# Edge features and normed rows scattered to their places when they are made, in a four-layer graph network

### What is the reference?

```python
edge_index = jnp.stack([src, dst])
x = _layernorm(x + _L0_gnn_ref(x, edge_index, ...))                 # attention, 4 heads
x = _layernorm(x + _L1_gnn_ref(x, edge_index, edge_attr_64, ...))   # attention, 8 heads, edge features
x = _layernorm(x + _L2_gnn_ref(x, ..., edge_index))                 # three hops; here dst = edge_index[0]
x = _layernorm(x + _L3_gnn_ref(x, edge_index, ...))                 # three hops, messages weighted
# layer 1, scores:
a_edge = jnp.einsum('ehc,hc->eh', (edge_attr @ W_e).reshape(-1, HEADS, C), att_edge)
alpha = jax.nn.leaky_relu(a_src[src] + a_dst[dst] + a_edge, NEG_SLOPE)
# layer 2, one hop:
agg = jax.ops.segment_sum(h[src], dst, num_segments=n) / deg
h = jax.nn.relu(agg @ W_agg[l] + h @ W_self[l] + b_hid[l])
```

### What does the change do?

In the sort, the features are loaded in edge order, and each edge's 64 features are scattered by Pool to the edge's rank in a new table EA; layer 1 then reads them by SP's queue in line. In layer 1, Pool scatters each normed row to its place of X2s as well, beside the store to X2; layer 2's first hop reads its own rows from X2s in line, and the gathers from X2 and the stores of X2s go away. `gathered` is now true of layer 3's first hop alone.

```diff
@@ prepare
+        keyU, rankU = sb("keyU", [R, TILES], U32), sb("rankU", [R, TILES], U32)
+        feat = sb("feat", [R, TILES, 64])
+        s_feat, s_rank, s_ranked = sem("s_feat"), sem("s_rank"), sem("s_ranked")
-        seq, zero = sb("seq", [TILES, 2, R]), sb("zero", [2, 1])
+        seq, zero = inF, sb("zero", [2, 1])
@@ prepare, sync
             load_weights(e, K, A, W, *tables)
+            e.dma_start(feat[:], A["edge_attr_64"].rearrange("(t p) d -> p t d", p=R)).then_inc(s_feat, 16)
...
+            e.wait_ge(s_ranked, 16 * TILES)
@@ prepare, gpsimd
             e.tensor_tensor(dinv[:], deg[:], half[:], ALU.pow).then_inc(s_dinv, 1)
+            e.wait_ge(s_feat, 16)
+            e.wait_ge(s_rank, 1)
+            for t in range(TILES):
+                e.indirect_dma_start(S["EA"], bass.IndirectOffsetOnAxis(ap=rankU[:, t:t + 1], axis=0),
+                                     feat[:, t, :], None).then_inc(s_ranked, 16)
@@ prepare, vector
             e.tensor_tensor(rank[:], first[:], tie[:], ALU.add)
+            e.drain()
+            e.tensor_copy(rankU[:], rank[:, 0, :]).then_inc(s_rank, 1)
@@ layers01
+    placed = [sum(16 * J for c in range(2 * half, r + 1) if c % YS == r % YS) for r in range(ROWS)]
...
         def y_free(e, r):
             if r >= YS:
                 e.wait_ge(s_st[r % YS], stored[r - YS])
+            if r - YS >= 2 * half:
+                e.wait_ge(s_place[r % YS], placed[r - YS])
@@ layers01, sync
                     move(e, ow[s % 2], rows_of(S["X1"], s % half), s_x1[s % 2])
+                    if s == half:
+                        e.wait_ge(s_free, 2 * half)
+                    move(e, ea[s % 2], rows_of(S["EA"], s % half), s_ea[s % 2])
             for i in range(YS):
                 e.wait_ge(s_st[i], max(stored[r] for r in range(ROWS) if r % YS == i))
+                e.wait_ge(s_place[i], max(placed[r] for r in range(ROWS) if r % YS == i))
@@ layers01, gpsimd
-                if s is not None and s >= 2:
+                if s is not None and 2 <= s < half:
                     e.wait_ge(s_Tm, score_use(s - 2) + 1)
                     if s < half:
                         fetch(A["x"], K["dstU0"], s, ie[s % 2], ow[s % 2], s_ie[s % 2], s // 2, s_ow[s % 2])
-                    else:
-                        e.wait_ge(s_free, 2 * half)
-                        fetch(A["edge_attr_64"], K["ordU"], s % half, ie[s % 2], ea[s % 2], s_ie[s % 2], s // 2,
-                              s_ea[s % 2])
+
+                r2 = row_in.get(k - 2)
+                if r2 is not None and layer(r2) == 1:
+                    i = r2 % YS
+                    e.tensor_copy(ib2[i][:], K["ownA" if msg(r2) else "ownB"][:, r2 % half * J:(r2 % half + 1) * J])\
+                        .then_inc(s_ib2[i], 1)
+                    e.wait_ge(s_ib2[i], placed[r2] // (16 * J))
+                    e.wait_ge(s_nrm, r2 + 1)
+                    for j in range(J):
+                        e.indirect_dma_start(S["X2s"], bass.IndirectOffsetOnAxis(ap=ib2[i][:, j:j + 1], axis=0),
+                                             y[i][:, j, :], None).then_inc(s_place[i], 16)
@@ layers01, tensor
-                        e.wait_ge(s_ea[s % 2], 16 * J * (s % half // 2 + 1))
+                        e.wait_ge(s_ea[s % 2], 32 * (s % half // 2 + 1))
@@ layers23
     def gathered(k):
-        return kind(k) in ((2, 0), (3, 0))
+        return kind(k) == (3, 0)
@@ layers23, sync
-                    e.wait_ge(s_st[hop_ago(n) % 2], stored[hop_ago(n)])
-                    src = {(2, 1): S["H"][1], (2, 2): S["H"][2], (3, 1): S["G"], (3, 2): S["Z"]}[kind(n)]
+                    if kind(n) != (2, 0):
+                        e.wait_ge(s_st[hop_ago(n) % 2], stored[hop_ago(n)])
+                    src = {(2, 0): S["X2s"], (2, 1): S["H"][1], (2, 2): S["H"][2], (3, 1): S["G"], (3, 2): S["Z"]}[kind(n)]
                     move(e, rows(ow[n % 3], n), rows_of(src, row(n)), s_line[n % 3])
...
-                    move(e, rows_of(S["X2s"] if kind(n) == (2, 0) else S["X3s"], row(n)), rows(ow[n % 3], n),
-                         s_swap[n % 3])
+                    move(e, rows_of(S["X3s"], row(n)), rows(ow[n % 3], n), s_swap[n % 3])
...
-                    c = hop_ago(hop_ago(n))
-                    e.wait_ge(s_swap[c % 3], swapped[c])
+                    if kind(n) == (3, 2):
+                        c = hop_ago(hop_ago(n))
+                        e.wait_ge(s_swap[c % 3], swapped[c])
@@ layers23, gpsimd
-                    if kind(n) == (3, 0):
-                        hop_stored(e, n)
-                    fetch(S["X2"] if kind(n) == (2, 0) else S["X3"], K["ownB" if steps[n][2] else "ownA"],
+                    hop_stored(e, n)
+                    fetch(S["X3"], K["ownB" if steps[n][2] else "ownA"],
@@ build
+        EA=scratch("EA", [E, 64]),
```

More of the change, by code:

```diff
@@ L589, in prepare @@
         hiB, loB = sb("hiB", [R, 2, TILES], BF16), sb("loB", [R, 2, TILES], BF16)
-        keyU = sb("keyU", [R, TILES], U32)
+        keyU, rankU = sb("keyU", [R, TILES], U32), sb("rankU", [R, TILES], U32)
+        feat = sb("feat", [R, TILES, 64])
+        s_feat, s_rank, s_ranked = sem("s_feat"), sem("s_rank"), sem("s_ranked")
         count, countB = sb("count", [R, LO]), sb("countB", [R, LO], BF16)
@@ L1216, in layers01 @@
         s_ow, s_x1, s_ie, s_ea = ([sem(f"{n}{i}") for i in range(2)] for n in ("s_ow", "s_x1", "s_ie", "s_ea"))
-        s_st = [sem(f"s_st{i}") for i in range(YS)]
+        s_st, s_place, s_ib2 = ([sem(f"{n}{i}") for i in range(YS)] for n in ("s_st", "s_place", "s_ib2"))
+        ib2 = [sb(f"ib2{i}", [R, J], U32) for i in range(YS)]
         s_seg, s_sg, s_bv, s_Tm, s_To, s_V, s_q, s_k, s_v, s_al, s_pr, s_ea_, s_ed = (sem(n) for n in (
```

### Where does the old version spend its time?

How to read it: one execution, slowest core, us unless ns; L and a number is a source line. 1 busy time by engine, 2 the same in 40 slices (tenths; PEclk the granted TensorE clock), 3 DMA queues, 4 the chain that set the end, 5 groups by cost and what they waited for, 6 DMA issues and landing times. The chain is left out here.

```text
span 3624.9 us, 37769 instructions
## 1 busy us (share of the span) xinstructions
PE 2902.6 (80%) x11517; PEld 1961.3 (54%) x11517; DVE 2053.9 (57%) x4835; ACT 987.6 (27%) x1795; POOL 1987.6 (55%) x2044
## 2 busy tenths in 40 slices
PE   5685999999999969776785747888978999999321
PEld 4463565566655546564683436776644565656211
DVE  8975666677667314689328934554552540255355
ACT  0051222222222213264220122223333333222221
POOL 1505677777777545565851267543767631042586
PEclk9997999999999979887675568999998999999655
DMA  4001111111111122223431267664748655254453
GB/s 139 2 2 27 25 32 33 32 32 34 34 34 29 29 61 53 63 70 103 116 86 34 63 178 186 169 176 133 171 120 236 187 163 133 66 135 103 123 125 87
DMA packets 305766, 328.71 MB, mean 91 GB/s; under 512 B 99797, under 2 KB 254460, under 8 KB 304978
## 3 DMA queue, kind: packets, MB, share of 16 engines
q0 software_dynamic: 117120, 115.20, 13.4%
q1 hardware_dynamic: 114432, 129.69, 13.3%
q10 hardware_dynamic: 74060, 81.94, 7.6%
HBM read 197.20 MB, written 123.30 MB: 88 GB/s over the span
## 5 line engine op out<-in xcount | busy, mean ns | idle before, releaser
L55 PE MATMUL l_ring<-l_owT,k_W 128*128 128x500 f32 x640 | 281.4, 599 | 11.1 <-DVE l_owT L2267 11.1
L318 PE MATMUL dense_ring<-dense_g,k_W 128*128 128x500 f32 x640 | 271.5, 582 | 0.0
L2253 DVE TENSOR_TENSOR_SCAN l_agg<-l_seg,l_carry,l_ring 128x500 f32<-128x500 bf16 x140 | 167.0, 1240 | 151.5 <-PE l_ring L2094 142.2
L2094 PE MATMUL l_ring<-k_ident,l_ms 125*128 125x125 f32 x560 | 87.8, 312 | 198.0 <-DVE l_ms L2240 193.3
L2015 POOL DMA_INDIRECT l_ow<-X,l_io x160 | 203.7, 1273 | 50.3 <-issue 35.3
L55 PEld LDWEIGHTS l_ring<-l_owT,k_W 128*128 128x128 f32 x640 | 123.6, 196 | 155.5 <-issue 142.3
L384 ACT ACTIVATE dense_g<-dense_ring,k_b 128x500 f32<-128x500 f32 x160 | 108.3, 677 | 345.5 <-PE dense_ring L318 345.1
L2177 ACT ACTIVATE l_owT<-l_ring 128x500 f32<-128x500 f32 x180 | 94.7, 584 | 383.3 <-PE l_ring L2082 379.1
L318 PEld LDWEIGHTS dense_ring<-dense_g,k_W 128*128 128x128 f32 x640 | 121.6, 190 | 139.0 <-issue 138.0
L2094 PEld LDWEIGHTS l_ring<-k_ident,l_ms 125*128 125x128 f32 x560 | 74.8, 162 | 217.7 <-DVE l_ms L2240 203.3
L2082 PE MATMUL l_ring<-k_ident,l_ow 125*128 125x125 f32 x880 | 122.4, 289 | 78.6 <-DMA l_ow<-X,l_io 75.6
(11 more groups left out here) (454 smaller groups left out, 7268.0 us busy)
## 6 DMA issues: line engine op xcount, KB each, us to landing
X<-l_y ACTq DMA_DIRECT2D x40, 448.0 KB
H<-l_y ACTq DMA_DIRECT2D x40, 448.0 KB
l_ow<-H SPq DMA_DIRECT2D x40, 448.0 KB
G<-l_y ACTq DMA_DIRECT2D x20, 896.0 KB
l_ow<-G SPq DMA_DIRECT2D x20, 896.0 KB
l_own<-X SPq DMA_DIRECT2D x20, 448.0 KB
X2s<-l_ow SPq DMA_DIRECT2D x20, 448.0 KB
l_res<-X2s SPq DMA_DIRECT2D x20, 448.0 KB
```

Of the source, the lines that this page charges most:

```text
L55: mm = e.matmul(out, w[:, k, m * P:(m + 1) * P], xT[:, k, :], start=first and k == 0, stop=last and k == blocks - 1)
L318: mm = e.matmul(ring[:, slot[n], 0:C], wt[:, k, m * P:(m + 1) * P], xin[:, k, :], start=k == 0, stop=k == nb - 1)
L2094: mm = e.transpose(bank((n, "m", b))[:, j * R:(j + 1) * R], rows(ms[q % 3], n)[:, j, b * P:(b + 1) * P], K["ident"][0:R, 0:R])
L2253: e.tensor_tensor_scan(a[:, b, :], sg[:, c * C:(c + 1) * C], bank((n, "m", b))[:, 0:C], carry[:, b:b + 1], ALU.mult, ALU.add).then_inc(s_e ...
```

### How long did it take before?

| | |
|---|---|
| median of 3 runs | 3617.32 us |
| the profiled execution | 3626.61 us, its span 3624.9 us |
| mean granted clock of TensorE | 0.868 of full speed |
| PE busy | 2902.6 us (80%) |
| DVE busy | 2053.9 us (57%) |
| Pool busy | 1987.6 us (55%) |
| ACT busy | 987.6 us (27%) |
| indirect transfers of own rows in layers 2 and 3 (`l_ow<-X,l_io`) | 160, each 1.21 us of Pool, 0.3 us between two |
| `dinv`, Pool's last operation in the sort | starts at 146.9 us, takes 13.2 us |
| Pool's wait from there to its next operation | 111.2 us |
| scatters to the output, issue to landing | 3.8 us |

### What did the forecast say?

It took DVE as the bound in layer 1's last ten rows and counted PE's waits in layer 2's first hop. Terms 8 - 9 + 8 + 24 gave 31 us faster, about 3586 us, 8 times in 10 between 3562 and 3612.

### What happened to the run time?

Faster: a run takes 0.64% less time than it did.

The changed kernel took 3601.01 us, the median of 6 runs (3596.85 to 3601.76), against 3620.1 us for the kernel before in the same series (3612.6 to 3625.44): a ratio of 0.9936, 95% interval 0.9919 to 0.9953. The profiled execution of the changed kernel has a span of 3595.9 us and a mean granted clock of 0.870 (before: 3624.9 us and 0.868).

The account below looks back on a forecast made before the run.

Parts of the forecast that it names:

- The hop's gain: Layer 2's first hop: 24 us back of PE's 34.5 us of waits for own rows and weighted messages.
- PE start 8 us sooner after the boundary: Start of layer 2's first hop: own rows by line let PE start about 8 us sooner.
- The boundary of the layers: End of layer 1: four scatters follow the last norm's scale, so the boundary comes 9 us later.
- The first term: End of layer 1: about 3 us of delay, the last four scatters standing behind those of the row before.
- The sort: Sort: forty scatters, some 60 us, fit into Pool's 111.2 us of idle time; no effect expected.
- Layer 1's scores: Layer 1's scores: 40 gathers leave Pool, about 40 scatters come in, load unchanged; gain of 8 us.
- The strongest way to the other side: Layer 1's 20 rows: Pool, waiting for ACT's normed row, loses its lead, 2 us each; chance of slower 0.10.
- the bad case: Whole kernel, if Pool loses its lead in layer 1's 20 rows: 40 us, giving 3627 us.

### Why the prediction held, and where its terms missed

The forecast was 31 us faster, 3586 us within 3562 to 3612; measured was 3601.0 us, 19 us faster by the medians and 23 by the ratio. The place of the gain was right and its size too small; two losses were missed or mis-sized. That the sum came out so near is in part luck: in the profiled executions the first hop won 58 us where the forecast had 32 (24 us less waiting, 8 us of earlier start), and against that stand 15 us in the sort, put at nothing, 14 us at the boundary of the layers, put at 9, 10 us of later start of layer 2's first tile, put at 8 us of gain, and a gain in layer 1's scores that was not there, put at 8.

**Main cause.** Layer 2's first hop was bound by Pool's issue of indirect gathers: 4 of them for a tile's own rows, 1.2 us each and 0.3 us between, on an engine that also had to gather the messages: while the ten tiles of own rows were worked on, Pool was busy for 69.6 of 86 us and had 0.3 us gaps for most of the rest. With the 80 gathers gone, the stretch from layer 1's last norm to the last aggregated product of layer 2 (its second hop's) fell from 413.3 to 368.5 us, and to 369.0 and 369.7 us in two other kernels with the same code there. With the gathers put back on Pool and only the 20 stores of the gathered tiles left out, it was 419.7 us and the kernel took 3647.3 us; with the gathers gone and a store of every tile put back, 382.8 us and 3610.9 us. So the gathers are worth the gain, and the 10 MB of stores are worth nothing while Pool binds and 14 us of the stretch when it does not.

**The hop's gain.** The forecast took 34.5 us of PE's waits, for own rows and for weighted messages, and expected 24 of them back. The term was too small because it summed waits only, and took two thirds of them. In the first hop the gain is 58 us, 61.6 us with the second. PE's idle time in the first hop fell by 35.5 us, and of those two waits 0.3 us are left; the other 22.5 us are PE doing the same instructions in less time, at a granted clock of 0.93 and 1.00 instead of 0.80 and 0.88, which rose as the gaps closed. The forecast also had PE start 8 us sooner after the boundary, since own rows come by line. This step failed and went the other way: the first tile came 24 us after the start of the block, 14 before. The line loads stand behind two loads of 1.25 MB on the same queue, while Pool's gathers had run beside them. Moving those two loads behind the first three tiles brought the first tile 11 us forward, and the time stayed (3604.5 us): the first aggregated product came no earlier. The share of the DMA engines was 0.83 to 1.06 in the first 37 us of that block, which fits a bound by bytes; it was not tested by taking bytes away.

**The boundary of the layers.** The forecast had it 9 us later: 3 us because the last row's scatters stand behind those of the row before, and 6 us to issue them. The last norm came 6.7 us later beyond the delay that was there before, and the end of the block another 7 us: 14 us. The first term was too small, because the delay repeats: in the last rows each row's norm began on Pool only when the four scatters of the row before were issued.

**The sort.** The forecast put it at nothing, since 40 scatters fit into Pool's idle time. This step failed: it cost 15.4 us. I asked only whether Pool had room for the scatters, and it had. The cost came from the load that feeds them: 1.28 MB in rows of 256 bytes, issued in 0.8 us on SP's queue, held the next entry of the queue for 17.9 us, and that entry was the table that Pool's gathers wait for. With the two lines exchanged the sort ended at 274.4 us instead of 286.8, and the kernel took 3585.4 us. The 3 us that remain may be the scatters'.

**Layer 1's scores.** The forecast had 8 us of gain although as many scatters come to Pool as gathers leave it. This step failed: measured was a gain under 1 us (the delay is 15.4 us at the sort's end and 14.8 us at the last score). The two halves are each larger. With the features read by line and no scatters of normed rows, the distance from the first product of layer 0's scores to the last of layer 1's fell by 14 us; with the scatters beside it PE waited 13.2 us more for messages, and the gain was gone. With the scatters and the feature gathers both on Pool the distance grew by 37 us, from 554.9 to 592.1 us.

**The strongest way to the other side** was that Pool, waiting for ACT's row before it fetches messages, loses its lead. In the changed kernel the waits were there, 33.8 us in four of them in layer 1's scores, but PE waited only 4 us for messages behind them, so they cost little. The kernel with the scatters to X2s but the features still gathered by Pool took 3627.1 us, against 3618.7 us for the kernel before in that series. That this is the time I had given for the bad case is luck: it came by Pool's load (130 us of work instead of 100 in that stage), and Pool waited for ACT for only 8 us there.

**The parts are not additive.** Features by scatter and line alone: 3617.9 us, no difference. Normed rows by scatter alone: 3627.1 us, slower by 0.17%. Both: 3601.0 us. The features' part is the room on Pool in which the other part's scatters fit.

The Trainium skill's page "DMA: Bandwidth & Descriptors", section "Issuing engines are not separate DMA queues", says that issuing from several engines only saves the time on the sequencer, "which is usually small relative to the DMA itself". In this case it is not: with the same bytes of own rows and a DMA share of only 0.56, gathers issued by Pool gave 85 us for ten tiles and line loads issued by SP 51 us, and Pool was busy issuing for 69 of the 85 us, so here the measurement decides. What the Trainium skill's page "Perfetto Trace Analysis" says under "DMA Optimizations", that balancing over the engines may help where the issuing engine looks busy and not the transfer, agrees with the trace of the kernel before: Pool was busy for 69.6 of the 86 us of the same ten tiles.

### What carries over to other kernels?

Where an indirect gather can become an indirect scatter at the producer, count the issue time on the issuing engine in both stages: the move pays if the stage that receives it has room, and here it had room only because another gather had been taken out of it first. A load that a new path needs is also an entry in a queue; look at which transfer stands behind it. Whether it was this load's size or its small rows that held the queue was not tested. And when waits of PE are to be removed, price the same instructions at the clock they will then get, not only the waits.

### What did the runs show of the hardware that was not expected?

- One load of 5000 rows of 256 bytes, issued in 0.78 us, let the next transfer on the same queue be issued only over 17.9 us (1.3 us without it; 0.9 us with the two in the other order).
- PE's busy time for the same 275 instructions was 60.6 us at a granted clock of 0.80 and 50.3 us at 0.93. Over the first two hops of layer 2 the higher clock was worth 25 of 61 us.
- Pool's scatters of 256-byte rows took 1.79 us each on the mean (median 1.35, longest 4.1) beside DVE's list operations, and DVE's own short operations there 382 ns instead of 357; scatters of 1 KB rows beside other work took 1.29 us.
- At a DMA share of 1.06 and 262 GB/s, putting the wanted transfers ahead of two loads of 1.25 MB in their queue moved the first tile forward by 11 us and the first aggregated product not at all.
